# A graph network kernel: two-byte counts, early index copies, and a layer that opens with five matmuls of the dense chunk

## What was changed

There are three edits. The counts and the matrix of ones become two-byte floats (at most 980 keys in a partition, and whole numbers up to 2048 are exact). The first body of each layer from block 2 on does, in its slot 0, the first five matmuls of the dense chunk (steps 0 and 1, and the first half of step 2) ahead of the turn of the first rows; their old places in that body stay empty. And the indices of a chunk are copied ahead of the last indirect transfer of the chunk before it, also over the ends of loop bodies (gathers) and in the last stage (scatters).

```diff
-        CNT = sb("CNT", [P, 1])
+        CNT = sb("CNT", [P, 1], F16)
+        ONES16 = sb("ONES16", [P, P], F16)
...
+            def run(kk, which, s):
+                part = first if which == 1 else second
+                if part is not None:
+                    for h in chains(b):
+                        part(eng, b, m, kk, h, s)
+
             def stage(kk, u, c):
-                if u in places:
-                    which, s = places[u]
-                    part = first if which == 1 else second
-                    if part is not None:
-                        for h in chains(b):
-                            part(eng, b, m, kk, h, s)
+                opening = isinstance(kk, int) and kk == 0
+                if opening and places is CH_A and u == 0:
+                    for which, s in CH_OPENING:
+                        run(kk, which, s)
+                elif u in places and not (opening and places[u] in CH_OPENING):
+                    run(kk, *places[u])
...
+        CH_OPENING = [CH_A[0], CH_C[0], CH_A[1], CH_B[1], CH_C[1]]
...
+            def rows_of_sums(G, n_staged, ring, table):
+
+                specs = [(lambda u, t: ring[:, u, t, 0, :], table, SUMI)]
+                stage_indices(pool, G, 0, 0, specs)
+                with pool.Fori(0, BODIES - 1) as kk:
+                    for u in range(UN):
+                        gather(pool, G, n_staged, kk, u, specs, False, True)
+                for u in range(UN):
+                    gather(pool, G, n_staged, BODIES - 1, u, specs, False, False)
...
-            edge_bodies(pool, lambda kk, u: gather(pool, G_L1A, 13, kk, u, [(lambda u, t: GA[:, u, t, 0, :], TAB[0], SUMI)]))
+            rows_of_sums(G_L1A, 13, GA, TAB[0])
...
-            def scatter(kk, u):
-                hold(pool, scattered[u], kk * 64)
-                pool.tensor_copy(IST[:, u, 0, :], OUTI[:, bass.ds((kk * UN + u) * TPC, TPC)]).then_inc(idx_staged, 1)
+            def stage_targets(kk, w):
+
+                hold(pool, scattered[w % UN], (kk + w // UN) * 64)
+                pool.tensor_copy(IST[:, w % UN, 0, :], OUTI[:, bass.ds((kk * UN + w) * TPC, TPC)]).then_inc(idx_staged, 1)
+
+            def scatter(kk, u, more):
                 hold(pool, idx_staged, 17 * ECH + kk * UN + u + 1)
                 hold(pool, scaled[0], Q_FIN * ECH + kk * UN + u + 1)
                 for t in range(TPC):
+                    if t == TPC - 1 and more:
+                        stage_targets(kk, u + 1)
                     pool.indirect_dma_start(out, bass.IndirectOffsetOnAxis(IST[:, u, 0, t:t + 1], 0), SAT[:, u, t, :], None,
                                             bounds_check=N - 1, oob_is_err=False).then_inc(scattered[u], 16)
...
-                        nc.tensor.matmul(pH[:, 0:1], ONES[:, :], CNT[:, :], start=True, stop=True).then_inc(bis_pe, 1)
+                        nc.tensor.matmul(pH[:, 0:1], ONES16[:, :], CNT[:, :], start=True, stop=True).then_inc(bis_pe, 1)
...
+            nc.vector.memset(ONES16[:, :], 1.0)
```

More of the change, by code:

```diff
@@ L58 @@
 NBP = DROW + 2 * FROW
+COUNTS_EXACT = 2048
 NC1 = DROW + FROW
 STEPS = 2 * (BLOCKS - 2)
+assert NC1 <= COUNTS_EXACT
 assert ECH % UN == 0 and DCH == 2 * ECH and EROW == 2 * P and LAST % 8 == 0
@@ L1179, in _ @@
             barrier(pool, 9)
-            edge_bodies(pool, lambda kk, u: gather(pool, G_L1A, 13, kk, u, [(lambda u, t: GA[:, u, t, 0, :], TAB[0], SUMI)]))
+            rows_of_sums(G_L1A, 13, GA, TAB[0])
             table_done(pool, S_L1B)
-            edge_bodies(pool, lambda kk, u: gather(pool, G_L1B, 14, kk, u, [(lambda u, t: GA[:, u, t, 0, :], TAB[1], SUMI)]))
+            rows_of_sums(G_L1B, 14, GA, TAB[1])
             barrier(pool, 10)
@@ L1185, in _ @@
                 table_done(pool, S_R1 + n)
-                edge_bodies(pool, lambda kk, u: gather(pool, G_R1 + n, 15 + n, kk, u, [(lambda u, t: GAW[:, u, t, 0, :], TABW[n], SUMI)]))
+                rows_of_sums(G_R1 + n, 15 + n, GAW, TABW[n])
                 barrier(pool, 11 + n)
@@ L1206, in scatter @@
                 for t in range(TPC):
+                    if t == TPC - 1 and more:
+                        stage_targets(kk, u + 1)
                     pool.indirect_dma_start(out, bass.IndirectOffsetOnAxis(IST[:, u, 0, t:t + 1], 0), SAT[:, u, t, :], None,
                                             bounds_check=N - 1, oob_is_err=False).then_inc(scattered[u], 16)
-            edge_bodies(pool, scatter)
+            pool.tensor_copy(IST[:, 0, 0, :], OUTI[:, 0:TPC]).then_inc(idx_staged, 1)
+            for u in range(UN):
+                hold(pool, idx_staged, 17 * ECH + u + 1)
+                hold(pool, scaled[0], Q_FIN * ECH + u + 1)
+                for t in range(TPC):
+                    if t == TPC - 1:
+                        if u + 1 < UN:
+                            pool.tensor_copy(IST[:, u + 1, 0, :], OUTI[:, (u + 1) * TPC:(u + 2) * TPC]).then_inc(idx_staged, 1)
+                        else:
+                            stage_targets(0, UN)
+                    pool.indirect_dma_start(out, bass.IndirectOffsetOnAxis(IST[:, u, 0, t:t + 1], 0), SAT[:, u, t, :], None,
+                                            bounds_check=N - 1, oob_is_err=False).then_inc(scattered[u], 16)
+            with pool.Fori(1, BODIES - 1) as kk:
+                for u in range(UN):
+                    scatter(kk, u, True)
+            for u in range(UN):
+                scatter(BODIES - 1, u, u + 1 < UN)
             for u in range(UN):
@@ L1433, in add_up @@
                 pe.wait_ge(to_pe, h)
-                nc.tensor.matmul(pH[:, 0:1], ONES[:, :], CNT[:, :], start=True, stop=True).then_inc(from_pe, 1)
+                nc.tensor.matmul(pH[:, 0:1], ONES16[:, :], CNT[:, :], start=True, stop=True).then_inc(from_pe, 1)
             def top_k(n):
```

## What the kernel has to compute

```python
edge_index = jnp.stack([src, dst])                 # dst is sorted
x = _layernorm(x + _L0_gnn_ref(x, edge_index, ...))  # U-net: 6 blocks of 2 layers, two top-k poolings
x = _layernorm(x + _L1_gnn_ref(x, edge_index))       # two segment sums
x = _layernorm(x + _L2_gnn_ref(x, edge_attr_64, ..., edge_index))  # two layers, W: 3*64 -> 64
x = _layernorm(x + _L3_gnn_ref(x, edge_weight, src, dst, 100000))  # scaled segment sum

def mp_block(bi, x, src, dst, ew, emask, n_nodes):   # a block of the U-net
    for l in range(2):
        msg = jnp.where(emask[:, None], ew[:, None] * x[src], 0.0)
        agg = jax.ops.segment_sum(msg, dst, num_segments=n_nodes)
        h = jax.nn.relu(jnp.concatenate([x, agg], axis=-1) @ W1[bi, l] + b1[bi, l])
        x = x + h @ W2[bi, l] + b2[bi, l]

def pool(di, x, ..., k):
    score = jax.nn.relu(x @ w / jnp.linalg.norm(w))
    topv, perm = jax.lax.top_k(score, k)
```

## The kernel as it stood

| stretch of the span, us | length | PE busy | DVE busy | POOL busy | granted PE clock |
|---|---|---|---|---|---|
| layer 2 of block 2, 3734 to 4108 | 374 | 367.88 | 272.38 | 231.11 | 1.00 |
| layer 1 of block 3, 4121 to 4410 | 289 | 283.60 | 184.72 | 206.53 | 1.00 |
| gathers of the first sum pass, 6200 to 6470 | 270 | 253.59 | 166.63 | 188.29 | 1.00 |
| last stage, 8268 to 8589 | 321 | 118.52 | 95.64 | 201.83 | 0.62 |

### Profiler output for the unedited kernel

One profiled execution on the slowest core, in us unless ns is written; L12 is line 12 of the kernel. 1 busy time (PEld: TensorE's weight loads), 2 busy tenths in 40 slices (PEclk: granted clock), 3 DMA queues, 4 the chain that ended last, 5 costly groups with the idle time before them and its releaser, 6 DMA issues.

```text
span 8589.0 us, 123517 instructions
## 1 busy us (share of the span) xinstructions
PE 6643.9 (77%) x23020; PEld 3277.3 (38%) x23020; DVE 4494.5 (52%) x7133; ACT 3050.0 (36%) x6766; POOL 4490.6 (52%) x5110
## 2 busy tenths in 40 slices
PE   5677757743999715999999998998699767767963
PEld 1122223322433213444444444444444443345652
DVE  6723343146543366667667567644666642066652
ACT  0033322311434302444444444433334444346741
POOL 0177738731644203655667767764170667713556
PEclk9899979975999857999999999999799879977985
DMA  0144443215654206445456556433345544344531
GB/s 23 32 133 135 137 109 81 61 27 157 175 154 121 84 10 164 113 125 145 117 129 159 118 128 157 116 92 77 95 108 128 134 126 119 103 132 156 180 112 39
DMA packets 1473253, 968.33 MB, mean 113 GB/s; under 512 B 1043056, under 2 KB 1173856, under 8 KB 1472784
## 3 DMA queue, kind: packets, MB, share of 16 engines
q1 hardware_dynamic: 770216, 554.32, 23.2%
q10 hardware_dynamic: 577370, 277.38, 11.2%
q0 software_dynamic: 125440, 134.09, 8.5%
HBM read 673.95 MB, written 292.73 MB: 113 GB/s over the span
## 4 chain that ended last, share of the span: by engine, by line
PE 51%; issue 16%; POOL 14%; DVE 10%; DMA 2%; SPq 2%; ACT 2%; DVEq 1%; POOLq 1%; ACTq 1%
POOL SCR L403 11%; PE pDH L588 6%; PE pDY L599 6%; PE pY L445 5%; PE pH L436 5%; PE pH L437 4%; PE pGA L418 3%; PE pSC L588 2%; PE pA L353 2%; PE pSE L599 2%; PE pDY L500 2%; PE pSE L500 1%; PE pDH L492 1%; PE pSE L643 1%; DVE SA L333 1%
## 5 line engine op out<-in xcount | busy, mean ns | idle before, releaser
L403 POOL DMA_INDIRECT SCR<-sums,IST x2744 | 2864.2, 1044 | 1470.0 <-issue 1320.4
L390 POOL COPY IST<-SUMI 128x4 int32 (+1 forms) x784 | 204.6, 261 | 1346.2 <-SPq L235 534.2
L457 ACT ACTIVATE sH<-pH,WED 128x512 f32<-128x512 f32 x588 | 404.2, 687 | 1348.9 <-PE pY L445 1329.7
L607 DVE SCALAR_TENSOR_TENSOR SCR<-pDY,SCR 128x512 f32<-128x512 f32 x560 | 418.4, 747 | 816.7 <-PE pDY L599 809.8
L353 PE MATMUL pA<-IDENT,SA 64*128 64x64 f32 x3528 | 447.8, 256 | 454.9 <-DVE SA L333 259.6
L462 DVE SCALAR_TENSOR_TENSOR X<-pY,WED,X 128x512 f32 (+1 forms) x588 | 440.1, 748 | 678.5 <-PE pY L445 672.6
L418 PE MATMUL pGA<-IDENT,SCR 128*128 128x128 f32 x2940 | 484.4, 291 | 333.6 <-DMA SCR<-sums,IST 245.5
L594 ACT ACTIVATE sDH<-pDH,SCR 128x512 f32<-128x512 f32 x560 | 384.9, 687 | 891.9 <-PE pDH L588 748.1
L588 PE MATMUL pDH<-SCR 128*128 128x512 f32 x1120 | 626.6, 642 | 74.9 <-DVE SCR L607 24.2
L436 PE MATMUL pH<-X,WED 128*128 (+1 forms) x1176 | 633.9, 621 | 29.4 <-ACT sGA L451 28.1
L418 PEld LDWEIGHTS pGA<-IDENT,SCR 128*128 128x128 f32 x2940 | 378.8, 150 | 727.3 <-issue 726.4
(11 more groups left out here) (275 smaller groups left out, 11548.6 us busy)
## 6 DMA issues: line engine op xcount, KB each, us to landing
SCR<-edge_factors SPq DMA_DIRECT2D x980, 128.0 KB
SCR<-dense_and_x_cols SPq DMA_DIRECT2D x394, 256.0 KB, 2.8
dense_and_x_cols<-SCR ACTq DMA_DIRECT2D x392, 256.0 KB, 2.4
sums<-SAT ACTq DMA_DIRECT2D x735, 128.0 KB
SCR<-sums SPq DMA_DIRECT2D x735, 128.0 KB
SCR<-dense_factors SPq DMA_DIRECT2D x396, 128.0 KB
SCR<-sums,IST POOLq DMA_INDIRECT x2744
SK<-keep_row SPq DMA_DIRECT2D x539, 64.0 KB
```

The costliest lines, as they stand in the source:

```text
L403: pool.indirect_dma_start(dest(u, t), None, table, bass.IndirectOffsetOnAxis(IST[:, u, n, t:t + 1], 0)).then_inc(rows_in[u], 16)
L457: nc.scalar.activation(sH[:, :], pH[:, :], ACT.Relu, bias=BE[:, 0:1]).then_inc(eh_relu, 1)
L607: nc.vector.scalar_tensor_tensor(out=COUT[:, h, :] if last else CX[:, h, :], in0=PDY[h][:, :], scalar=CW[:, s, 2 * P + 1:2 * P + 2], in1=C ...
```

## Measured

Change in run time: -1.4%.

The changed kernel takes 8465.26 us (median of 4 runs, 8463.02 to 8469.58) against 8588.2 us before: 122.9 us less, ratio 0.9861 with an interval from 0.9847 to 0.9875. The profiled execution has a span of 8462.5 us (8589.0 before).

| stretch | before, us | after, us | difference | forecast |
|---|---|---|---|---|
| first search, from its load of keys to its store of factors | 154.62 | 134.93 | -19.7 | |
| second search, from its load of keys to its store of kinds | 251.15 | 218.46 | -32.7 | -39 for both |
| block 2, two layers with two chains | 768.29 | 764.36 | -3.9 | -4 |
| blocks 3 to 5, six layers with one chain | 1845.40 | 1836.50 | -8.9 | -18 |
| passes behind the blocks | 1592.36 | 1578.21 | -14.2 | -8 |

A forecast was written before the change was run, and what follows sets the result against it. Different limits by stretch: a serial loop in the searches, GpSimd in the last stage, idle TensorE waiting for rows at layer starts. 39 + 42 + 8 + 22 = 111 us off 8588.78 gives 8478 us, range 8448 to 8510.

The forecast's parts named there:

- The last stage: Last stage: index copy one scatter earlier shrinks GpSimd's 1.03 us wait to 0.16 to 0.30, 0.85 us for 49 chunks: 42 us.
- The searches: Search for the k-th key: two-byte operands need one pass and shorter weights, 0.30 us in each of 129 rounds, about 39 us.
- The openings: Layer starts: four more matmuls fill TensorE's 9.49 us idle time; 3 us gained per layer from block 3 on.
- Block 2: Layer starts in block 2: little gain from the opening, since ten matmuls stand ahead of the turn.
- The gathers behind the blocks: Four passes behind the blocks: 24 waits of some 0.65 us at loop ends, half of them hidden, give 8 us.
- The way to no gain: Scatter landing holds the last stage, searches keep their round, openings delay first turns: about 8620 us; slower by over 0.2% 0.02.
- Its third part: Layer starts, in the way to no gain: the opening holds back the first turn of eight layers by 4 us.
- one theory: Count matmuls done twice: a second two-byte pass adds only about its load, 0.10 us a round, 13 us, 8478 us.

## Looking back

### Why the prediction was right, and which terms of its sum were not

The kernel went from 8588.2 to 8465.26 us, 122.9 us less. The main cause is two serial handoffs: 52 us in the top-k searches, where the matmul that adds up the counts over the partitions got shorter in each of 129 rounds, and 42 us in the last stage, where GpSimd no longer waits for its own index copy. Each was undone alone: with f32 counts the kernel took 8521.46 us (the searches 52.8 us longer in the trace), with the copy back behind the scatters 8507.56 us (the last stage 41.3 us longer). The forecast was 8478 us and its range, 8448 to 8510, held the time; two terms were too small and one too large. That the sum came within 13 us of the measured gain is in part luck: the searches gave 13 us more than their term, the openings 9 to 12 us less.

**The last stage, forecast 42 us, measured 42.3.** The step was: GpSimd is never free there, an index copy directly ahead of the scatter that needs it costs 1.03 us of idle time, one scatter earlier it costs 0.16 to 0.30. The trace after shows 0.17, and a chunk went from 6.07 to 5.21 us (medians). The copy itself, 0.2 us, was not removed; only the wait for its completion moved behind another scatter. That VectorE waited for scatters to land in this stage was no sign that landing set the pace. Its buffers were full behind a busy GpSimd, and the wait moved along with GpSimd: 139.1 us before, 100.6 us after, 137.5 us with the copy put back.

**The searches, forecast 0.30 us a round, measured 0.40 in each of 129 rounds.** The step that two-byte operands need one pass and shorter weights was right, its size was not: the term was 39 us and came out as 52. By the records nearly all of it is the weight load: the two f32 loads of one matmul cover 0.50 us, the one f16 load 0.10 us. No run changed the load alone. The number of passes alone does little: with each two-byte matmul of the counts done twice, the searches grew by only 3.7 us, 0.03 us a round. The Trainium skill says under "TensorE: Matmul & The Clock Gate", in the section "Weight-path perf modes — Fast Weight Load (FWL) and DoubleRow", that loads of 128 weights that aren't f32 are read in a faster way, and f32 gains nothing from it; it gives about twice the speed as measured on trn2. The trace agrees that f32 is the slower load, by three times: 0.104 us against 0.311 us for one load; that the faster way is the reason no run here shows.

**The openings, forecast 3 us for each of the six layers with one chain, measured about 1 us.** With the openings of these layers taken away the kernel took 8472.14 us, 6.9 us more, and between the traces before and after the change the six layers differ by 8.9 us. This is the step that failed. It said that four matmuls done at a layer's start, in the idle time before the first gathered rows, save 0.86 us each later, in every layer. That the opening would last some 13 us at the slow clock was said and came true: the first turn, the transposition of the gathered rows, started 13.4 to 13.5 us into each layer, against 8.6 to 12.5 us before. What the sum left out is what this does to the rest of the layer, and the trace shows three cases:

- In the two layers of block 3 the granted clock stayed at 0.50 (1.2 GHz) for 24 and 20 us instead of 16 and 17, and the work behind the opening ran at half speed that long. The first became 2.0 us longer, the second only 1.2 us shorter. In the first, the turn of the seventh chunk moved from 47.16 us into the layer to 48.42 us.
- In the first layer of block 4 the first rows had been there after 8.6 us. The opening held their turn back by 4.9 us, and nothing was gained (0.2 us longer).
- In the other three layers the clock rose after 15 us instead of 18, and they became 2.2, 3.2 and 4.5 us shorter, about the forecast.

That the late clock costs time is shown by kernels with the same code in these layers: the second layer of block 3 took 317.41 us where the clock rose after 14.7 us, and 319.24 to 319.43 us in four kernels where it rose after 20 us. Why the same opening gets the full clock after 15 us in one layer and after 24 us in another stays open.

The opening is a chain of dependent matmuls with gaps of about 0.8 us in which ScalarE or VectorE works. With small matmuls put into these gaps, the clock was up 3.15 us into the first of the layers, and the fourth turn came 4.7 us earlier. The Trainium skill, under "TensorE: Matmul & The Clock Gate", in the section "What's actually happening", puts it as "the default state is throttled, and activity releases the throttle". The trace agrees, by 0.50 in every 4 us from 4049 to 4073 with the gaps, and a matmul of 1.19 instead of 2.07 us 3.15 us into that layer without them.

The slow clock was not all of it. With the gaps filled the kernel went only to 8459.32 us. TensorE's waits for gathered rows in five layers rose from 2.4 to 14.6 us, half of it at the first two turns and half at the fourth or fifth: GpSimd starts the gathers of one chunk 5.1 to 5.5 us after those of the chunk before, whatever TensorE saves. Against the kernel before, the six layers then took 12.9 us less in the trace, 2.1 us each and still not 3.

**Block 2, forecast little (4 us), measured 3.9 us** in the stretch of its two layers: 768.29 us before, and 763.37 to 764.48 us in all seven kernels with the new opening there. The two chains alternate, and in the first layer the third matmul was already fast, 3.55 us after the first. The first turn came 5.4 us later there, which the eight matmuls that left the body and the earlier clock (up 3.7 instead of 9.1 us into the layer) more than paid for. No run took this opening away alone.

**The gathers behind the blocks, forecast 8 us, measured 9 to 15 us.** The step was 24 waits of 0.65 us at loop ends, half of them hidden. With the copies at the loop ends put back alone, the passes were 9 us longer in the trace, which is of the fastest of four runs, and the kernel was 15.4 us slower by its median, 8480.65 us; between the two it stays open.

The way to no gain that the prediction named did not come: neither the last stage nor the searches kept their time. Its third part, an opening that holds back the first turn, did come, by 0.9 to 4.9 us in the six layers with one chain, and it cost less than the 4 us a layer that were named.

### What to carry to other kernels

On an engine that is the limit of its stage, count the waits on its own results: a small copy directly ahead of the transfer that reads it left the engine idle for 1.03 us here, and with one other transfer between them it was 0.17 us. In a loop of one tiny matmul per round the load of its weights was, by the records, the price, and a two-byte type made it a third. Before moving dependent matmuls into an idle stretch, ask what the clock will be behind them and who limits next; two chains side by side filled the stretch here, one chain did not.

### What the runs showed that was not expected

A stretch with the same code differs from kernel to kernel: the six layers of blocks 3 to 5 took between 1835.43 and 1843.97 us in five kernels that had not been edited there, and each profile is one execution, up to 8 us off the median of its kernel. Much of it goes along with the granted clock: in the first 48 us of the six layers together it was low for 99 and 105 us in the two kernels with the shortest stretch, and for 117 to 118 us in the three others. A difference of 5 to 10 us between two kernels says little by its total. The kernel that did each count matmul twice shows how this misleads: its total rose by 11.9 us, just as one theory had it, while only 3.7 us stood where the edit was. The stretch of the edit itself was steadier: the last stage took 281.58 to 282.02 us in six kernels.
